# One stack of three turned on TensorE instead of through DRAM, and a new opening for k, in an eight-core block kernel

### What does this kernel compute?

```python
mod = (_silu(c) @ wmod).reshape(8, 6, 1, -1)      # sa, ca, ga, sb, cb, gb
h = _layernorm(x) * (1 + ca) + sa
# first sublayer
def _short_conv(x, w):                            # w: (128, 4)
    xp = jnp.pad(x, ((0, 0), (K - 1, 0), (0, 0)))
    return silu(sum(xp[:, t:t + L, :] * w[:, t] for t in range(K)))
k = _short_conv(h @ Wk.T, kconv_w)                # q, v alike
kb = l2norm(k) * beta
A = where(tri, 0, -kb @ k.T)                      # per chunk of 32, per head
T = inverse of (I - A);  u = T @ v;  w = T @ kb
for chunk: u_i = u - w @ S; o = q @ S + attn @ u_i; S = S + k.T @ u_i
# gates, mixing with two FIR paths, RMS norm, @ Wo.T; x = x + ga * that
# second sublayer
h = _layernorm(x) * (1 + cb) + sb
for e in range(4):                                # tiles of 128 tokens
    xm = _layernorm(h[e])[..., :128 // 2**e]
    q[e], k[e], v[e] = (xm @ w[:, :128 // 2**e].T + b for w, b in qkv)
attn = softmax(q @ k.T * 128**-0.5) @ v           # 8 heads, all 512 keys
out[e] = attn[e][:, :m] @ o_w[:m, :m].T + o_b     # padded; + h, gated, + x
```

### Which lines change?

The column c is put next to x in DRAM and on chip, and comes with x's first load. The four taps of k's convolution are loaded as one row into a cleared buffer, spread over the partitions by one TensorE product, and multiplied with Wk by VectorE; the second half of k (256 tokens) then comes from four accumulating TensorE products and one silu, while the first half is still made by ScalarE's copy and VectorE's three tap operations. The beta product moves behind the first k.k products. Tile 1's stack is turned by TensorE products like those of tiles 2 and 3, with banks 7, 1 and 6; the three parts of a stack (low keys, queries, high keys) and their copies are stages of their own. LAGS, the filler counts and the waits between stages are new; several semaphores for fills become one. The first tile's stack stays on DMA.

```diff
 LAGS = dict(
-    long_stats=(-4, -4, -4, -4),
...
+    long_stats=(-1, -5, -6, -6),
...
-    hidden=(2, 2, 1, 1),
-    gelu=(0, 4, 3, 5),
-    logits=(3, 3, 3, 9),
-    gate_logits=(3, 4, 4, 7),
...
+    hidden=(2, 2, 1, 4),
+    gelu=(1, 5, 3, 5),
+    logits=(3, 3, 3, 5),
+    gate_logits=(4, 4, 3, 6),
...
-    split0=(17, 18, 19, 21),
-    take_v=(24, 25, 25, 23),
-    rest1=(17, 17, 19, 22),
-    split1=(24, 20, 24, 21),
-    rest2=(22, 19, 21, 23),
-    split2=(38, 4, 39, 19),
-    stack=(27, 3, 28, 34),
-    take_stack=(52, 44, 26, 44),
-    stack_early=(31, 3, 22, 36),
-    take_stack_early=(37, 40, 25, 21))
...
+    split0=(16, 18, 22, 29),
+    take_v=(21, 24, 24, 31),
+    rest1=(16, 17, 19, 20),
+    split1=(19, 20, 23, 30),
+    rest2=(20, 20, 21, 21),
+    stack_low=(None, 20, 22, 22),
+    stack_q=(None, 20, 23, 27),
+    stack_high=(None, 22, 22, 40),
+    take_q=(None, 21, 24, 24),
+    take_low=(None, 24, 30, 41),
+    take_high=(None, 24, 27, 60))
 SCORES_LAG = {1: 27, 2: 27}
-TURNED = (2, 3)
-HIGH_BY_ACT = (3,)
-WARM = (16, 2, 4, 3, 0, 0)
+TURNED = (1, 2, 3)
+HIGH_BY_ACT = (1, 3)
+WARM = (11, 1, 2)
...
+        c_and_x = sb("c_and_x", 1 + T)
+        c_vector, x = c_and_x[:, 0:1], c_and_x[:, 1:]
...
+        taps_row = qk_rest[:, 0:TAPS * D]
...
-        low_bank, high_bank, q_bank = ([bank[b][0:ROWS].rearrange("p (h n) -> p h n", n=P) for b in (2, 0, 3)])
+        stack_bank = lambda t, part: bank[((7, 1, 6) if t == 1 else (2, 0, 3))[part]][0:ROWS].rearrange("p (h n) -> p h n", n=P)
+        low_bank, high_bank, q_bank = (partial(stack_bank, part=part) for part in range(3))
...
-                sp.dma_start(tiles(x)[:, 0:2, :], a["x"][:, 0:2, :]).then_inc(s("x_low_loaded"), 16)
+                sp.dma_start(c_and_x[:, 0:1 + HT], a["c_and_x"][:, 0:1 + HT]).then_inc(s("x_low_loaded"), 16)
...
                         pe.wait_ge(s("delta_ready"), NT)
+                        if 2 * step + (slot > 0) >= 4 * TC + LAGS["stack_high"][1]:
+                            pe.wait_ge(s("high_stacked"), 1)
                         to = 1
...
-                pe.wait_ge(s("onesb_filled"), 1)
+                pe.wait_ge(s("filled"), FILLED["onesb"])
                 warm(WARM[0])
+                pe.wait_ge(s("filled"), FILLED["constants"])
+                pe.wait_ge(s("taps1_loaded"), 16)
+                pe.matmul(bank[3], constants[:, 0:P], taps_row, start=True, stop=True).then_inc(s("taps1_spread"), 1)
+                warm(WARM[1])
                 pe.wait_ge(s("first_loaded"), 16)
                 pe.wait_ge(s("silu_ready"), 1)
...
-                warm(WARM[1])
+                warm(WARM[2])
 
                 pe.wait_ge(s("h_ready"), 1)
                 pe.matmul(bank[2][:, 0:HT], w_of[1], hT[:, 0:HT], start=True, stop=True).then_inc(s("k_made"), 1)
                 pe.wait_ge(s("h_high_ready"), 1)
-                pe.matmul(bank[3][:, 0:HT + BACK], w_of[1], hT[:, HT - BACK:], start=True, stop=True).then_inc(s("k_made"), 1)
-
-                pe.wait_ge(s("second_loaded"), 16)
-                pe.matmul(bank[5], second[:, SECOND["wbeta"]], hT[:], start=True, stop=True).then_inc(s("beta_made"), 1)
-                warm(WARM[2])
+                pe.wait_ge(s("wtap1_ready"), 1)
+                for d in range(TAPS):
+                    m = pe.matmul(bank[3][:, 0:HT], wtap4[:, 1, BACK - d, :], hT[:, HT - d:T - d], start=d == 0, stop=d == BACK)
+                m.then_inc(s("k_made"), 1)
...
-                    warm(WARM[3 + n])
+                    if n == 0:
+                        pe.wait_ge(s("second_loaded"), 16)
+                        pe.matmul(bank[5], second[:, SECOND["wbeta"]], hT[:], start=True, stop=True).then_inc(s("beta_made"), 1)
...
-                def stack(t):
-                    n = TURNED.index(t)
-                    if n == 0:
+                def turn_stack(t, z, to, hs, turned):
+                    for h in hs:
+                        for r in range(3):
+                            m = pe.matmul(to[:, h % LOWER], pick(z, r, h), parts5[:, t, r, z], start=r == 0, stop=r == 2)
+                    m.then_inc(s(turned), 1)
+
+                def stack_low(t):
+                    if t == 1:
                         pe.wait_ge(s("picks_loaded"), 16 * 2)
+                        pe.wait_ge(s("u_ready"), NC)
+                    elif t == 2:
                         pe.wait_ge(s("gelu_ready"), 2 * NT)
+                    else:
+                        pe.wait_ge(s("low_stacked"), t - 1)
+                    pe.wait_ge(s("split2"), t + 1)
+                    turn_stack(t, 1, low_bank(t), range(LOWER), "low_turned")
+
+                def stack_q(t):
+                    if t == 1:
+                        pe.wait_ge(s("delta_ready"), NT - 1)
+                    if t == 3:
+                        pe.wait_ge(s("q_stacked"), t - 1)
+                    turn_stack(t, 0, q_bank(t), range(queries(t)), "q_turned")
+
+                def stack_high(t):
+                    if t == 1:
+                        pe.wait_ge(s("delta_ready"), NT)
+                    elif t == 2:
                         pe.wait_ge(s("logits_taken"), NT)
                     else:
-                        pe.wait_ge(s("low_stacked"), n)
-                        pe.wait_ge(s("high_stacked"), n)
-                        pe.wait_ge(s("q_stacked"), n)
-                    pe.wait_ge(s("split2"), t + 1)
-                    for z, to, hs, turned in ((1, low_bank, range(LOWER), "low_turned"), (0, q_bank, range(queries(t)), "q_turned"),
-                                              (1, high_bank, range(LOWER, FH), "high_turned")):
-                        for h in hs:
-                            for r in range(3):
-                                m = pe.matmul(to[:, h % LOWER], pick(z, r, h), parts5[:, t, r, z], start=r == 0, stop=r == 2)
-                        m.then_inc(s(turned), 1)
+                        pe.wait_ge(s("high_stacked"), t - 1)
+                    turn_stack(t, 1, high_bank(t), range(LOWER, FH), "high_turned")
...
-                    elif i == 0:
+                    if i == 0:
...
-                act.dma_start(tiles(x)[:, 2:4, :], a["x"][:, 2:4, :]).then_inc(s("x_high_loaded"), 16)
-                act.dma_start(c_vector[:], a["c"]).then_inc(s("c_loaded"), 16)
+                act.dma_start(c_and_x[:, 1 + HT:], a["c_and_x"][:, 1 + HT:]).then_inc(s("x_high_loaded"), 16)
+                act.wait_ge(s("taps_row_cleared"), 1)
+                act.dma_start(taps_row[0:1, :], a["taps"][0:1, TAPS * D:2 * TAPS * D]).then_inc(s("taps1_loaded"), 16)
                 ln_exp_table(act)
-                act.wait_ge(s("c_loaded"), 16)
-                act.activation(silu[:, 1:2], c_vector[:], ACT.Exp, scale=-1.0).then_inc(s("c_exp"), 1)
-                act.wait_ge(s("constants_filled"), 1)
+                act.wait_ge(s("x_low_loaded"), 16)
+                act.activation(silu[:, 1:2], c_vector, ACT.Exp, scale=-1.0).then_inc(s("c_exp"), 1)
+                act.wait_ge(s("filled"), FILLED["constants"])
                 act.wait_ge(s("stats_ready"), 1)
                 steps.link(act.activation(lnv[:], mv3[:, :, 1], ACT.Ln, bias=eps_ln))
                 act.activation(rstd[:], lnv[:], ACT.Exp, scale=-0.5).then_inc(s("rstd_ready"), 1)
...
                 act.wait_ge(s("x_transposed"), 1)
                 act.activation(hT[:, 0:HT], bank[1][:, 0:HT], ACT.Identity, bias=modF[:, 0:1], scale=modF[:, 1:2]).then_inc(s("h_ready"), 1)
                 last_tap = first[:, FIRST["taps_k"].stop - 1:FIRST["taps_k"].stop]
+                act.wait_ge(s("k_made"), 1)
+                act.activation(kF[:, 0:HT], bank[2][:, 0:HT], ACT.Copy, scale=last_tap).then_inc(s("k_begun"), 1)
+                act.wait_ge(s("k_summed_taps"), 1)
+                act.activation(kF[:, 0:HT], kF[:, 0:HT], ACT.Silu).then_inc(s("k_ready"), 1)
+                act.wait_ge(s("k_made"), 2)
+                act.activation(kF[:, HT:], bank[3][:, 0:HT], ACT.Silu).then_inc(s("k_ready"), 1)
...
-                def take_stack(t):
+                def take_low(t):
                     act.wait_ge(s("low_turned"), TURNED.index(t) + 1)
-                    act.activation(kst[0:ROWS, 0:LOWER, P * t:P * t + P], low_bank, ACT.Copy).then_inc(s("low_stacked"), 1)
+                    act.activation(kst[0:ROWS, 0:LOWER, P * t:P * t + P], low_bank(t), ACT.Copy).then_inc(s("low_stacked"), 1)
+
+                def take_high(t):
                     if t in HIGH_BY_ACT:
                         act.wait_ge(s("high_turned"), TURNED.index(t) + 1)
-                        act.activation(kst[0:ROWS, LOWER:, P * t:P * t + P], high_bank, ACT.Copy).then_inc(s("high_stacked"), 1)
+                        act.activation(kst[0:ROWS, LOWER:, P * t:P * t + P], high_bank(t), ACT.Copy).then_inc(s("high_stacked"), 1)
...
+                dve.memset(taps_row, 0.0).then_inc(s("taps_row_cleared"), 1)
...
-                for n in range(2):
```

(103 more changed lines are left out.)

22 lines of the change are left out of this document (7 added, 15 removed).

### Where does the old version spend its time?

The page is one execution under the profiler, slowest core; times in us unless marked ns, Lnnn a source line. Parts: engine busy times, 40 slices in busy tenths (PEclk is TensorE's granted clock), DMA queues, the critical chain, the costliest instruction groups (busy, mean ns, idle before and its releaser), DMA issues.

```text
span 123.1 us, 4280 instructions; the slowest of 8 cores (119.6 to 123.1 us)
## 1 busy us (share of the span) xinstructions
PE 103.6 (84%) x1786; PEld 62.6 (51%) x1786; DVE 89.3 (73%) x346; ACT 58.8 (48%) x139; POOL 20.0 (16%) x38
## 2 busy tenths in 40 slices
PE   6987788999999999868879997805399896999992
PEld 2454427454544556546436653603287584526771
DVE  0468899999995675786998789787295989531931
ACT  4173417196411327718635944964114142489840
POOL 8013830000346930000000000000008300000000
PEclk9999999999999999999999999996556999599997
DMA  3899999810003000000000103471300000000011
GB/s 99 198 156 245 235 219 376 294 47 5 5 5 85 5 5 5 3 5 0 8 0 11 37 0 79 93 157 33 78 5 0 0 0 5 0 0 0 5 43 43
DMA packets 8450, 7.98 MB, mean 65 GB/s; under 512 B 6432, under 2 KB 7536, under 8 KB 8176
## 3 DMA queue, kind: packets, MB, share of 16 engines
q1 hardware_dynamic: 8144, 7.58, 24.4%
q10 hardware_dynamic: 288, 0.13, 0.5%
HBM read 6.67 MB, written 1.05 MB: 63 GB/s over the span
## 4 chain that ended last, share of the span: by engine, by line
DVE 41%; PE 35%; DMA 10%; issue 4%; ACT 4%; SPq 3%; ACTq 0%; DVEq 0%
PE psum L499 5%; DMA qk_slots<-parts 4%; PE psum L751 4%; PE psum L828 4%; DMA c_vector<-in_c 4%; DVE mx_tile L1432 3%; PE psum L775 3%; PE psum L859 2%; DMA early<-qk_slots 2%; DVE kF L1202 2%; PE psum L852 2%; SPq L460 2%; DVE early L1240 2%; PE psum L475 2%; SPq L463 1%
## 5 line engine op out<-in xcount | busy, mean ns | idle before, releaser
L499 PE MATMUL psum<-onesb 128*128 128x384 bf16 x99 | 21.8, 328 | 0.1
L1432 DVE TENSOR_REDUCE mx_tile<-psum 128x2 f32<-128x512 f32 (+4 forms) x16 | 9.9, 650 | 3.5 <-PE psum L775 3.4
L499 PEld LDWEIGHTS psum<-onesb 128*128 128x128 bf16 x99 | 8.1, 98 | 4.1 <-DVE paths L1310 0.3
L775 PE MATMUL psum<-early 96*128 96x128 bf16 (+3 forms) x41 | 6.4, 275 | 3.9 <-DMA early<-qk_slots 3.0
L1090 ACT ACTIVATE shared<-psum 128x512 f32<-128x512 f32 (+1 forms) x16 | 8.2, 570 | 2.2 <-PE psum L828 2.1
L1160 POOL TENSOR_TENSOR base<-h,fourth 128x512 f32<-128x512 f32 x1 | 1.3, 1266 | 48.3 <-DVE h L1399 48.3
L370 ACT ACT_TABLE_LOAD x6 | 7.7, 1283 | 1.7 <-PEq L1634 1.6
L480 PE MATMUL psum<-onesb 128*128 128x384 bf16 x25 | 7.0, 440 | 1.2 <-POOL onesb L1106 1.2
L980 ACT ACTIVATE WU<-psum 128x128 f32<-128x128 f32 x8 | 2.2, 278 | 11.0 <-PE psum L635 11.0
L520 PE MATMUL psum<-hT,early 128*128 128x512 f32 (+3 forms) x16 | 7.3, 598 | 0.0
L775 PEld LDWEIGHTS psum<-early 96*128 96x128 bf16 x41 | 3.2, 107 | 6.2 <-issue 3.2
(11 more groups left out here) (268 smaller groups left out, 255.6 us busy)
## 6 DMA issues: line engine op xcount, KB each, us to landing
shared<-in_toep SPq DMA_DIRECT2D x1, 1536.0 KB, 16.3
fourth<-in_fourth SPq DMA_DIRECT2D x1, 1098.0 KB, 20.1
third<-in_third SPq DMA_DIRECT2D x1, 838.0 KB, 17.7
picks<-in_picks SPq DMA_DIRECT2D x1, 576.0 KB, 17.3
early<-qk_slots SPq DMA_DIRECT2D x3, 192.0 KB, 2.9
early<-in_taps SPq DMA_DIRECT2D x2, 256.0 KB, 8.4
qk_slots<-parts SPq DMA_DIRECT2D x4, 96.0 KB, 2.4
first<-in_first SPq DMA_DIRECT2D x1, 258.0 KB, 3.2
```

The lines of the kernel that those rows point to most:

```text
L499: pe.matmul(bank[to][:, P:], onesb[:, 0:P], onesb[:], start=False, stop=True, skip_group_check=True)
L775: ins = pe.matmul(bank[MAX_BANKS[i]][:, keys * m:keys * m + keys], qst[0:ROWS, h, P * tq:P * tq + P], kst[0:ROWS, h, first_key:first_key + ...
L1432: dve.tensor_reduce(mx3[:, t - 1, ns[0]:ns[-1] + 1], bank[MAX_BANKS[i]][:, 0:keys * len(ns)].rearrange("p (m k) -> p m k", k=keys), AX, AL ...
```

### How long did it take before?

| | |
|---|---|
| time, median of 3 runs (lowest to highest) | 124.63 us (124.41 to 125.74) |
| the profiled execution: its own time, span of its slowest core | 124.94 us, 123.1 us |
| PE busy | 103.6 us (84%) |
| DVE busy | 89.3 us (73%) |
| ACT busy | 58.8 us (48%) |
| POOL busy | 20.0 us (16%) |
| chain that ended last, by engine | DVE 41%, PE 35%, DMA 10%, issue 4%, ACT 4% |
| chain, DMA shares | `qk_slots<-parts` 4%, `c_vector<-in_c` 4%, `early<-qk_slots` 2% |

### What was expected?

The prediction took one chain in the opening and the DMA of tile 1's stack, with the scores behind it, to bound the kernel: 124.63 - 1.7 (opening) - 3.3 (stack) = 119.6 us, range 117.3 to 122.6.

### What happened to the run time?

Change in run time: -5.2%.

| | before | after |
|---|---|---|
| time, median of 6 runs each | 125.17 us (124.41 to 125.79) | 118.82 us (117.87 to 119.41) |
| ratio, with its 95% interval | | 0.9484 (0.9416 to 0.9553) |
| profiled execution: time, span of its slowest core | 124.94, 123.1 us | 119.10, 116.7 us |
| PE, DVE, ACT busy | 103.6, 89.3, 58.8 us | 105.5, 88.9, 58.8 us |

What follows compares the result with a forecast made beforehand.

Steps and rivals of the forecast that it cites:

- The stage table: Order in which the in-order engines issue the stages: claimed only to reorder, given no gain.
- Tile 1's stack by products: TensorE products replace the DMA out and back: scores about 4 us earlier, 3.3 us counted at the end.
- The clock: TensorE's granted clock, 0.50 in 85 to 88 us: its staying up was counted as part of the 3.3 us.
- The opening: Chain from the loads of x and c through k's taps: 1.7 us less, the scan starting that much earlier.
- The start of about 1 us from c in the first load: Silu of c and normalisation about 1 us earlier; the product spreading the taps may give some back.
- the taps: Three of six tap operations for k go, about 1.5 us of VectorE, against one spreading product and four TensorE products.
- some tenths: Loss in the kernel's start from the later beta product on TensorE, some tenths of a us.
- The way to the other side: Strongest case against: waits from the new order and a late row of taps eat 6 us, 125.9 us; slower 0.04.
- Stages and tile 1's stack waiting on one another: Hazard in the scan: the in-order engines' new order causes mutual waits; part of a 6 us loss.
- The late row of taps: Hazard at the kernel's start: the product spreading the taps waits for its row; part of a 6 us loss.

### Why was the prediction right in its time and wrong in its reasons?

The forecast was 119.6 us with a range of 117.3 to 122.6 and a chance of 0.90 for faster; the time was 118.82 us, and 6.35 us went where 5.0 were forecast. Its sum, though, put the gain in the wrong places, and it was in part luck that it came close: a term of 3.3 us that is worth nothing by itself stood in for a term of 3.9 us that was put at nothing. The main cause of the outcome is the stage table with its filler counts.

- **The stage table "only reorders; I give it nothing."** This step failed. With the new table and filler counts alone, tile 1's stack still on DMA and the old opening, the kernel took 120.76 us, 0.9691 of before: 3.9 us, over half of the gain. With the new opening and the new stack but the old table it took 125.25 us, 1.0026 of before: no gain. With the new order and the old filler counts it took 122.19 us, 0.9769. Two things are seen in the profiles. The scan's last chunk came 1.95 us earlier from the same start; 0.9 us of that arises in the first four of its 16 chunks and only with the new filler counts, and 1.0 us in the last step with the new order. And VectorE makes tile 0's third part at 70.25 us instead of 74.95, so that the one queue that carries the stacks of tiles 0 and 1 was free earlier for tile 1, and the first score product started at 84.20 us instead of 87.95 with the DMA still in use. How much of the 3.9 us each is worth was not tested by itself.

- **Tile 1's stack by products: 3.3 us, "part of it from the clock staying up."** The term was sized by a wait of the old order, and it failed. The stack alone took 125.26 us, 1.0066 of before. The 36 products did take 2.2 us, as counted, and the transfer was gone, but the first scores started at 86.85 us instead of 87.95, 1.1 us earlier and not 4; for the products and a copy now stood in front of tile 2's residual in VectorE's order (idle 2.02 us, residual at 81.03 us for 79.03), TensorE waited 3.50 us for the norm behind it, and tile 3's mixed rows came 1.65 us later. The page "PSUM — Partial Sum Buffer" of the Trainium skill says, under "Engine vs sequencer instructions", that the queues of ScalarE, VectorE and GpSimd are strict FIFO; the trace agrees, with VectorE idle 2.02 us in front of the copy of the queries and the residual behind it taken up only after that. On top of the new table the stack takes 1.3 to 2.4 us off the time, with intervals of about 1 us to either side, and 0.3 to 0.55 us off the last output of the median core. The argument saw the DMA wait at 85 to 88 us on the chain, and not that TensorE had already waited 3.45 us for tile 2's norm ahead of it.

- **The clock.** That its return is part of the gain was right as far as the profiles show; that it comes with the stack was wrong. With the stack alone the mean granted clock of 80 to 94 us was 0.65 on the slowest core, as before, and with the new order and old fillers 0.63. It rose to 0.88 to 1.00 with the new filler counts, and to 1.00 on all eight cores in the changed kernel. The mean is a mix of two levels, 0.50 (1.2 GHz) and 1.00 (2.4 GHz): in the kernel before it read 1.00 in 80 to 84 us, in which TensorE was busy for 0.47 us, then 0.53 in 84 to 88 us and 0.50 in 88 to 92 us. The page "TensorE: Matmul & The Clock Gate" of the Trainium skill says, under "What's actually happening", that "the default state is throttled, and activity releases the throttle"; the trace agrees by the same numbers. The new filler counts are worth 0.8% of the time (0.9769 to 0.9691), which is within the noise, and 2.3 us at the last output of the median core (117.05 to 114.75); how much of that is the clock and how much the scan's 0.9 us was not separated.

- **The opening: 1.7 us.** The mechanism was right, the size was off. By the matrix A, the first operation that needs all of k, 0.9 us were gained. The start of about 1 us from c in the first load became 0.4 us at k's first product (7.93 us for 8.32), and the taps gave the 1.4 us that were counted (1.51 us for 2.95). The later product for beta makes VectorE wait 0.52 us, which is the "some tenths" of the forecast. What had no term is the sum of squares of k's first half: it stood ahead of the last transpose of k and now stands behind it, so that the transpose starts 2.2 us earlier but 0.6 us of this goes into that sum and its wait. Of the 0.9 us, 0.4 us reached the end in the old order (124.70 us, 0.9968, not clear of zero), and 0.2 to 1.3 us in the new one.

- **The way to the other side** named two hazards, and both exist in part. Stages and tile 1's stack waiting on one another is what the old table with the new stack shows, at no gain rather than at a loss of 6 us. The late row of taps came on two of eight cores in one profile, that of the changed kernel with tile 1's stack put back on DMA; on one of them the matrix A started 1.5 us later than on a core where the row came in time.

### What carries over to other kernels?

A table that says when each in-order engine issues each stage is a change like any other: give it a term. An idle time in front of an operation on a critical loop is not yet that term: here a wait of 0.60 us for logits in front of u went, and with the old fillers u came no earlier, as VectorE then waited for TensorE. A wait on the chain is worth only the distance to the next chain on the same engines, and replacing a transfer by products puts them into those engines' order; a DMA wait can also be shortened by starting the work in front of it in the same queue. Place fillers for the clock in the idle time itself: 32 of them put in front of work cost 3.1 us here, and the new counts, which have fewer of them in the scan's first step, brought its fourth chunk 0.9 us earlier.

### What was unexpected in the hardware?

- The first 512-column f32 product of the opening took 2.04 us on one core and 1.31 us on another of the same profile, both with a granted clock listed as 1.00. On the slow one TensorE had idled 0.53 us in front of it. The fillers tell that the listed clock is not the whole story there: on both cores nearly all of those ahead of the product took 527 ns each, as fillers at a granted clock of 0.50 do. The next filler behind the product took 0.33 us on the fast core and 0.53 us on the slow one. That the idle time kept the slow core at the lower pace is not shown by a run.
- The 18 fillers placed in front of the scores took up to 527 ns each at a granted clock of 0.50, against 326 ns, the median of the fillers in the kernel before.
